# Decoding with two plane buffers and fewer drains, and staging buffers cut from two to one

**Trace summary.** One profiled execution on the slowest core, in us unless ns is written; L12 is line 12 of the kernel. 1 busy time (PEld: TensorE's weight loads), 2 busy tenths in 40 slices (PEclk: granted clock), 3 DMA queues, 4 the chain that ended last, 5 costly groups with the idle time before them and its releaser, 6 DMA issues. The chain is left out here.

```text
span 6959.1 us, 37120 instructions; the slowest of 8 cores (6912.9 to 6959.1 us)
## 1 busy us (share of the span) xinstructions
PE 2591.8 (37%) x11649; PEld 1090.5 (16%) x11649; DVE 4489.8 (65%) x4835; ACT 300.8 (4%) x394; POOL 388.6 (6%) x404
## 2 busy tenths in 40 slices
PE   0555444454445542005300012225444444434366
PEld 0222211222112211001100001002111111111122
DVE  0444555545554456857888878887888888887500
ACT  4000000000000000010000010000000000000000
POOL 0000000000000000000000000000000000000000
PEclk9676666777667775557655556667777777768699
DMA  5000000000000001120000020101111111114355
GB/s 215 21 22 22 21 22 26 28 21 22 21 32 22 22 15 38 42 99 28 20 18 23 18 73 23 60 23 61 52 49 52 50 48 52 49 41 140 107 200 202
DMA packets 86269, 365.04 MB, mean 52 GB/s; under 512 B 10870, under 2 KB 10870, under 8 KB 72758
## 3 DMA queue, kind: packets, MB, share of 16 engines
q1 hardware_dynamic: 56026, 252.82, 10.6%
q0 software_dynamic: 30048, 109.86, 4.5%
HBM read 286.61 MB, written 76.02 MB: 52 GB/s over the span
## 5 line engine op out<-in xcount | busy, mean ns | idle before, releaser
L150 DVE TENSOR_TENSOR wt<-wt,plane 128x2048 bf16<-128x2048 bf16 x1935 | 2370.5, 1225 | 145.8 <-issue 1.3
L148 DVE TENSOR_SCALAR plane<-gb,lutb 128x2048 bf16<-128x2048 bf16 x1935 | 1457.4, 753 | 154.7 <-issue 4.8
L829 PE MATMUL ps_g<-arena,w1sb 128*128 128x512 bf16 x1376 | 401.4, 457 | 878.8 <-DVE arena L862 792.8
L373 PE MATMUL ps_tr<-eye_sb,xn_bf 128*128 128x128 bf16 x512 | 64.7, 305 | 1386.9 <-DVE xn_bf L194 1356.7
L383 PE MATMUL ps_rot<-wk_bf,xnT_sb 128*128 128x512 bf16 x2048 | 544.3, 426 | 33.6 <-DVE xnT_sb L341 33.6
L956 PE MATMUL ps_d<-arena 128*128 128x512 bf16 x1376 | 346.6, 399 | 375.6 <-DMA arena<-w2h 356.9
L395 PE MATMUL ps_rot<-wv_bf,xnT_sb 128*128 128x512 bf16 x2048 | 479.8, 389 | 0.0
L345 DVE TENSOR_SCALAR K_sb<-ps_rot,dk_sb 128x512 bf16<-128x512 f32 x128 | 96.1, 751 | 519.4 <-PE ps_rot L386 519.4
L350 DVE CAST V_sb<-ps_rot 128x512 bf16<-128x512 f32 x128 | 88.5, 691 | 422.2 <-PE ps_rot L398 422.2
L829 PEld LDWEIGHTS ps_g<-arena,w1sb 128*128 128x128 bf16 x1376 | 153.2, 114 | 1120.0 <-issue 1019.9
L755 PE MATMUL ps_w<-arena 128*128 128x512 bf16 x512 | 142.0, 446 | 474.0 <-DVE arena L775 303.7
(11 more groups left out here) (83 smaller groups left out, 1327.6 us busy)
## 6 DMA issues: line engine op xcount, KB each, us to landing
arena<-w2h SPq DMA_DIRECT2D x172, 512.0 KB, 3.4
xt<-xb SPq DMA_DIRECT2D x32, 1024.0 KB, 4.8
gi<-g POOLq DMA_DIRECT2D x86, 256.0 KB, 3.9
w0h<-wt POOLq DMA_DIRECT2D x43, 512.0 KB, 3.0
w1h<-wt POOLq DMA_DIRECT2D x43, 512.0 KB, 3.0
w1sb<-w0h SPq DMA_DIRECT2D x43, 512.0 KB, 3.3
w2sb<-w1h SPq DMA_DIRECT2D x43, 512.0 KB, 4.3
w2h<-wt POOLq DMA_DIRECT2D x43, 512.0 KB, 3.1
```

The lines of the kernel that those rows point to most:

```text
L148: vector.tensor_scalar(plane[:], gb[:], float(v), lutb[:, v : v + 1], ALU.is_equal, ALU.mult)
L150: vector.tensor_tensor(wt[:], wt[:], plane[:], ALU.add)
L373: i = tensor.transpose(ps_tr[:, kk * 128 : (kk + 1) * 128], xn_bf[:, dc * 128 : (dc + 1) * 128], eye_sb[:])
L829: i = tensor.matmul(pg[:, h2 * 512 : (h2 + 1) * 512], w1sb[:, dc * 128 : (dc + 1) * 128], xnT_own[:, dc, h2 * 512 : (h2 + 1) * 512], start ...
```

**Starting point.**

| what | us |
|---|---|
| time, median of 2 runs (7022.53 to 7052.59) | 7037.56 |
| time of the profiled execution | 6960.66 |
| span of its slowest core | 6959.1 |
| VectorE busy | 4489.8 (65%) |
| TensorE matmuls busy | 2591.8 (37%) |
| ScalarE busy | 300.8 (4%) |
| VectorE's longest wait in the Q stage, for the first product | 76.2 |
| VectorE's longest wait in the output projection, for the first product | 25.5 |
| the first 16 copies of half tiles in the output projection, from the first start to the last end | 45.4 |

**Computes.**

```python
xn = layernorm(x)
# attention, 16 heads of 128
Q = relu(xn @ Wq.T + bq) * decay;  K = relu(xn @ Wk.T + bk) * decay;  V = xn @ Wv.T + bv
KV = einsum('bhnd,bhne->bhde', K, V);  Ksum = K.sum(axis=2)
Z = 1 / (einsum('bhnd,bhd->bhn', Q, Ksum) + 1e-6)
attn = (einsum('bhnd,bhde->bhne', Q, KV) * Z) @ Wo.T + bo
# feed-forward, 5504 inner columns, w = lut[idx]
h = silu(xn @ lut[gate_idx].T) * (xn @ lut[up_idx].T)
out = x + attn + h @ lut[down_idx].T
```

**Modification.** In `g_vec` the scaled comparisons write to `plane` and `plane2` in turn; the drain between an addition and the next comparison is gone, and the one between a comparison and its addition stays. The staging tiles `xtb1`, `xtb2` and `xtb5` become one each instead of two, so that each load waits until the tile has been read, and the four bf16 bias rows live only in the stages that use them. The biases of Q and of the output projection are now loaded in those stages, through the same single staging tile, instead of in the first block (where two DMAs and two copies fall away). Token tiles of the KV stage and the first weights keep two buffers.

```diff
@@ -142,12 +139,13 @@
             vector.wait_ge(s_gc, k + 1)
             if k > 0:
                 vector.wait_ge(s_go, 16 * k)
+            planes = [plane, plane2]
             vector.tensor_scalar(wt[:], gb[:], 0.0, lutb[:, 0:1], ALU.is_equal, ALU.mult)
             for v in range(1, 16):
+                vector.tensor_scalar(planes[v % 2][:], gb[:], float(v), lutb[:, v : v + 1],
+                                     ALU.is_equal, ALU.mult)
                 vector.drain()
-                vector.tensor_scalar(plane[:], gb[:], float(v), lutb[:, v : v + 1], ALU.is_equal, ALU.mult)
-                vector.drain()
-                vector.tensor_tensor(wt[:], wt[:], plane[:], ALU.add)
+                vector.tensor_tensor(wt[:], wt[:], planes[v % 2][:], ALU.add)
             i = vector.drain()
             inc(i, "s_gv", s_gv, 1)
 
...
@@ -447,10 +441,10 @@
             def _(sync):
                 bwait(sync)
                 for t in range(OT):
-                    if t >= 2:
-                        sync.wait_ge(s_ve, vB1(t - 2, 4))
-                    d = sync.dma_start(out=xtb1[t % 2][:], in_=xo[t * 128 : (t + 1) * 128, :])
-                    inc(d, f"s_x{t % 2}", s_xp[t % 2], 16)
+                    if t >= 1:
+                        sync.wait_ge(s_ve, vB1(t - 1, 4))
+                    d = sync.dma_start(out=xtb1[0][:], in_=xo[t * 128 : (t + 1) * 128, :])
+                    inc(d, "s_x0", s_xp[0], 16)
                 bdone(sync)
 
             @blk.scalar
...
@@ -523,7 +517,9 @@
 
         Q_sb = arena[:, 16384:32768].rearrange("p (a b) -> p a b", a=H)
         esB2 = contextlib.ExitStack()
-        xtb2 = [esB2.enter_context(nc.sbuf_tensor(f"xtb2_{i}", [128, D], F32)) for i in range(2)]
+        xtb2_0 = esB2.enter_context(nc.sbuf_tensor("xtb2_0", [128, D], F32))
+        xtb2 = [xtb2_0, xtb2_0]
+        bq_bf = esB2.enter_context(nc.sbuf_tensor("bq_bf", [1, D], BF16))
         wbig = arena[:, 32768:65536].rearrange("p (a b) -> p a b", a=DC)
         ps_q = [esB2.enter_context(nc.psum_tensor(f"ps_q{i}", [128, 512], F32)) for i in range(4)]
 
@@ -533,26 +529,30 @@
             @blk.sync
             def _(sync):
                 bwait(sync)
+                d = sync.dma_start(out=xtb2[0][0:1, :], in_=bq)
+                inc(d, "s_x0", s_xp[0], 16)
                 for dc in range(DC):
-                    if dc >= 2:
-                        sync.wait_ge(s_sc, SB2 + (dc - 2) + 1)
-                    d = sync.dma_start(out=xtb2[dc % 2][:], in_=wqT[dc * 128 : (dc + 1) * 128, :])
-                    inc(d, f"s_x{dc % 2}", s_xp[dc % 2], 16)
+                    sync.wait_ge(s_sc, SB2 + dc + 1)
+                    d = sync.dma_start(out=xtb2[0][:], in_=wqT[dc * 128 : (dc + 1) * 128, :])
+                    inc(d, "s_x0", s_xp[0], 16)
                 bdone(sync)
 
             @blk.scalar
             def _(scalar):
                 bwait(scalar)
+                scalar.wait_ge(s_xp[0], XB2[0] + 16)
+                i = scalar.copy(bq_bf[:], xtb2[0][0:1, :])
+                inc(i, "s_sc", s_sc, 1)
                 for dc in range(DC):
-                    scalar.wait_ge(s_xp[dc % 2], XB2[dc % 2] + 16 * (dc // 2 + 1))
-                    i = scalar.copy(wbig[:, dc, :], xtb2[dc % 2][:])
+                    scalar.wait_ge(s_xp[0], XB2[0] + 16 * (dc + 2))
+                    i = scalar.copy(wbig[:, dc, :], xtb2[0][:])
                     inc(i, "s_sc", s_sc, 1)
                 bdone(scalar)
 
             @blk.tensor
             def _(tensor):
                 bwait(tensor)
-                tensor.wait_ge(s_sc, SB2 + DC)
+                tensor.wait_ge(s_sc, SB2 + DC + 1)
                 u = 0
                 for qc in range(H):
                     for h2 in range(2):
...
@@ -706,7 +706,9 @@
 
         woacc = arena[:, 49152:65536].rearrange("p (a b) -> p a b", a=OT)
         esB5a = contextlib.ExitStack()
-        xtb5 = [esB5a.enter_context(nc.sbuf_tensor(f"xtb5_{i}", [128, 1024], F32)) for i in range(2)]
+        xtb5_0 = esB5a.enter_context(nc.sbuf_tensor("xtb5_0", [128, 1024], F32))
+        xtb5 = [xtb5_0, xtb5_0]
+        bo_bf = esB5a.enter_context(nc.sbuf_tensor("bo_bf", [1, D], BF16))
         wohalf = arena[:, 16384:32768].rearrange("p (a b) -> p a b", a=DC)
         ps_w = [esB5a.enter_context(nc.psum_tensor(f"ps_w{i}", [128, 1024], F32)) for i in range(2)]
 
@@ -716,27 +718,37 @@
             @blk.sync
             def _(sync):
                 bwait(sync)
+                d = sync.dma_start(out=xtb5[0][0:1, :], in_=bo[0:1, 0:1024])
+                inc(d, "s_x0", s_xp[0], 16)
+                sync.wait_ge(s_sc, SB5a + 1)
+                d = sync.dma_start(out=xtb5[0][0:1, :], in_=bo[0:1, 1024:2048])
+                inc(d, "s_x0", s_xp[0], 16)
                 for hf in range(2):
                     for dc in range(DC):
                         j = hf * DC + dc
-                        if j >= 2:
-                            sync.wait_ge(s_sc, SB5a + (j - 2) + 1)
-                        d = sync.dma_start(out=xtb5[j % 2][:],
+                        sync.wait_ge(s_sc, SB5a + j + 2)
+                        d = sync.dma_start(out=xtb5[0][:],
                                            in_=woT[dc * 128 : (dc + 1) * 128,
                                                    hf * 1024 : (hf + 1) * 1024])
-                        inc(d, f"s_x{j % 2}", s_xp[j % 2], 16)
+                        inc(d, "s_x0", s_xp[0], 16)
                 bdone(sync)
 
             @blk.scalar
             def _(scalar):
                 bwait(scalar)
+                scalar.wait_ge(s_xp[0], XB5a[0] + 16)
+                i = scalar.copy(bo_bf[0:1, 0:1024], xtb5[0][0:1, :])
+                inc(i, "s_sc", s_sc, 1)
+                scalar.wait_ge(s_xp[0], XB5a[0] + 32)
+                i = scalar.copy(bo_bf[0:1, 1024:2048], xtb5[0][0:1, :])
+                inc(i, "s_sc", s_sc, 1)
                 for hf in range(2):
                     for dc in range(DC):
                         j = hf * DC + dc
-                        scalar.wait_ge(s_xp[j % 2], XB5a[j % 2] + 16 * (j // 2 + 1))
+                        scalar.wait_ge(s_xp[0], XB5a[0] + 16 * (j + 3))
                         if hf == 1:
                             scalar.wait_ge(s_mm, MB5a + 8)
-                        i = scalar.copy(wohalf[:, dc, :], xtb5[j % 2][:])
+                        i = scalar.copy(wohalf[:, dc, :], xtb5[0][:])
                         inc(i, "s_sc", s_sc, 1)
                 bdone(scalar)
 
```

More of the change, by code:

```diff
@@ L84, in build @@
         epsat = es0.enter_context(nc.sbuf_tensor("epsat", [128, 1], F32))
[L85 to L88, removed]
         st = es0.enter_context(nc.sbuf_tensor("st", [128, 16], F32))
@@ L93, in build @@
         plane = es0.enter_context(nc.sbuf_tensor("plane", [128, D], BF16))
+        plane2 = es0.enter_context(nc.sbuf_tensor("plane2", [128, D], BF16))
         KV_sb = es0.enter_context(nc.sbuf_tensor("KV_sb", [128, H * 128], BF16))
@@ L208, in build @@
         ps_tr = esA.enter_context(nc.psum_tensor("ps_tr", [128, 1024], BF16))
+        bk_bf = esA.enter_context(nc.sbuf_tensor("bk_bf", [1, D], BF16))
+        bv_bf = esA.enter_context(nc.sbuf_tensor("bv_bf", [1, D], BF16))
         with nc.Block() as blk:
@@ L219, in _ @@
                 C["s_misc"] += 6 * 16
[L220 to L223, removed]
                 for j in range(32):
@@ L227, in _ @@
                     if j < 2:
-                        sync.wait_ge(s_sc, 4)
+                        sync.wait_ge(s_sc, 2)
                     else:
-                        sync.wait_ge(s_sc, 5 + (j - 2) + 1)
+                        sync.wait_ge(s_sc, 3 + (j - 2) + 1)
                     d = sync.dma_start(out=xt[j % 2][:], in_=src[dc * 128 : (dc + 1) * 128, :])
@@ L251, in _ @@
                 scalar.copy(bv_bf[:], xt[1][0:1, 0:D]).then_inc(s_sc, 1)
-                scalar.wait_ge(s_misc, 8 * 16)
-                scalar.copy(bq_bf[:], xt[0][0:1, 0:D]).then_inc(s_sc, 1)
-                scalar.copy(bo_bf[:], xt[1][0:1, 0:D]).then_inc(s_sc, 1)
                 scalar.copy(lut_b[:], lut_s[:]).then_inc(s_sc, 1)
-                C["s_sc"] += 5
+                C["s_sc"] += 3
                 for j in range(32):
@@ L427, in build @@
         esB1 = contextlib.ExitStack()
-        xtb1 = [esB1.enter_context(nc.sbuf_tensor(f"xtb1_{i}", [128, D], F32)) for i in range(2)]
+        xtb1_0 = esB1.enter_context(nc.sbuf_tensor("xtb1_0", [128, D], F32))
+        xtb1 = [xtb1_0, xtb1_0]
         xnb1 = arena[:, 16384:18432]
@@ L462, in _ @@
                         scalar.wait_ge(s_mm, mB1(t - 1, 2))
-                    i = ln_scalar_pre(scalar, xtb1[t % 2], xnb1)
+                    i = ln_scalar_pre(scalar, xtb1[0], xnb1)
                     inc(i, "s_sc", s_sc, 1)
@@ L476, in _ @@
                 for t in range(OT):
-                    vector.wait_ge(s_xp[t % 2], XB1[t % 2] + 16 * (t // 2 + 1))
-                    i = ln_vec_sum(vector, xtb1[t % 2])
```

(6 more changed lines are left out.)

**Estimate beforehand.** The prediction took VectorE, rebuilding 129 weight blocks, to bound nearly all of the kernel. From 7037.6 us, drains -305, start copies -6 and loads +103 us gave -208 us: about 6830 us, range 6775 to 6895.

**Outcome.** Change in run time: -4.1%.

| kernel | time, us (median, all runs) |
|---|---|
| before, 10 runs | 7005.99 (6931.15 to 7052.59) |
| changed, 12 runs | 6759.56 (6689.8 to 6854.83) |

The ratio changed/before is 0.9588, 95% interval 0.9539 to 0.9636: faster by 4.1% (3.6 to 4.6%). In some executions the cores of one die show a lower granted clock and end up to 2.5% later; the ratio above still counts some of these for the kernel before (6983.5 to 7024.9 us), and without them 6679.3 to 6693.8 us stand against 6930.6 to 6933.6 us, a ratio near 0.965.

A forecast was written before the change was run, and what follows sets the result against it.

The forecast's parts named there:

- the net gain: Whole kernel: 305 us from drains and 6 us at the start, less 103 us of load costs, gives 208 us.
- a base of 7037.6 us: Whole kernel: the time before the change, from which the forecast subtracted 208 us.
- what a drain costs: Decoded blocks: a removed drain saves the 75 to 80 ns gap and allows 0.08 us overlap, about 0.16 us.
- everything saved is exposed: Decoded blocks: nearly all of the 305 us saved on VectorE was expected to show in the kernel's time.
- The stage that normalises the core's own tokens: Own-token stage: 30 us of decoding behind each load, so the single staging tile loses nothing.
- the gain, by 20 us: Decoded blocks: 1935 removed drains at 0.16 us each save 305 us.
- the price of single staging: Q stage and output projection: slower loads through single tiles cost about 103 us in all.
- In the Q stage 58 us: Q stage: 16 weight tiles at 7.1 instead of 3.7 us cost 54 us, the bias 4 us.
- In the output projection 40 us: Output projection: first sixteen half tiles at 5 instead of 2.8 us cost 34 us, two bias pieces 6 us.
- The 5 us allowed for the second half of its weights: Output projection: the second half of weights was hidden with slack that just lasts; 5 us allowed.
- The two copies dropped at the start: Start of the kernel: two bias copies fewer, at 1.9 us a copy, save some 6 us.
- The fear on the other side: Decoded blocks: the remaining drain waits for two instructions and cancels the gain; kernel ends at about 7130 us.

**Why the prediction was wrong by a little.**

In short: with 1935 drains gone the kernel gained 325 us in decoding and at its start some 5 us more, and lost 84 to 88 us to slower weight loads: 247 us net on undisturbed cores. The prediction had this mechanism, sized the net gain at 208 us and subtracted it from a base of 7037.6 us that was itself 32 us too high.

**Right: what bounds the kernel and what a drain costs.** The prediction said that VectorE bounds the kernel, and that a missing drain saves both the gap behind it and the overlap that undrained neighbours have. The main cause of the measured gain is the removal of 15 of 31 drains in each of 129 decoded blocks. VectorE's instructions there start 0.07 to 0.08 us after the end of the one before when a drain lies between them, and 0.08 us before that end when none does. A value of the table took 2.133 us and now takes 1.965, so a drain is worth 0.168 us, and 1935 of them 325 us. With all drains put back into the changed kernel, and nothing else, core 3 took 7007.9 us instead of 6677.8: 330.1 us. With 903 of the 1935 put back it took 6827.0 us: 149.2 us, or 0.165 us each (0.176 on the mean of the eight cores). That the second plane carries the gain is refuted by the first of these: it had both planes and took 1.0155 times the time of the kernel before.

Two statements of the Trainium skill bear on this. The Trainium skill (VectorE: DVE Perf Modes, section "The DRAIN you can't avoid") says that the next instruction does not start until the pipeline is empty, that one which is not held starts earlier, and that leaving out the semaphores between chained instructions saves nothing. No run here timed semaphores; for an explicit drain instruction the measured 0.168 us decides, and an undrained instruction did start 0.08 us before the recorded end of the one in front. The Trainium skill (Perfetto Trace Analysis, section "Optimizing Scalar/DVE Operations") says that part of a VectorE instruction's recorded time, the acknowledgement of its write, overlaps the next instruction; that undrained records overlap by 0.08 us in this trace agrees with it in kind, though no run here shows what the overlapping part consists of.

**Right: everything saved is exposed.** The prediction expected nearly all of the saving to show. From stage to stage the time of core 3 moved by the number of decoded blocks times 2.52 us, with the load costs where they apply, to within some 5 us: 43 blocks in the gate and up stage gave 106.1 us of 108.4. Its last stretch, the down product with six blocks, gave 6.9 of 15.1 us, but 13.7 on the mean of cores 0 to 3. The stage that normalises the core's own tokens was forecast to lose nothing by its single tile, and did not: VectorE's one wait for a token tile there was 10.4 us before and 8.9 after.

**Mis-sized: the gain, by 20 us.** The forecast took 0.16 us for a drain, the gap and the overlap rounded; it measured 0.168. The comparison's record also shrank from 753 to 746 ns, which no row of the kernel before could show for this instruction.

**Mis-sized: the price of single staging, 103 us forecast, 84 to 88 measured.** In the Q stage 58 us were forecast and 46 to 50 measured. The estimate charged sixteen tiles with 3.4 us more each. Its step of 7.1 us held 0.3 us for two handshakes, which no row showed; the measured step is 1.9 us of copy and some 4.95 us between copies, with load and handshakes in it. Fifteen steps went from 3.73 to 6.85 us, 46.8 us in all; the bias took 5.3 us (from its issue at 2928.1 to that of the first tile at 2933.4), but the first tile reached its copy in 4.9 us instead of 6.9: 46.8 + 5.3 - 2.0 = 50.1 us. In the output projection 40 us were forecast and 37 to 38 measured. The 5 us allowed for the second half of its weights did not come. The two copies dropped at the start were put at 6 us; VectorE's first normalised tile came 5.4 us earlier on the mean of the eight cores (157.0 against 162.4), though no run changed this alone.

**The steps that failed: the base and the net gain.** The sum began at 7037.6 us, the median of the only two executions then known, though the profiled execution of the same kernel had taken 6960.7 us. Ten executions give 7006.0, 32 us lower. The net gain was put at 208 us, the two mis-sized terms above 35 to 39 us too low; the medians lie 246 us apart. 32 + 38 = 70 us is the whole distance from 6830 to 6760. With either of the two mended, a range of the same width would have held the time. The fear on the other side, that the remaining drain would take back what the removed one gave, was unfounded: it costs 77 ns an addition (148.6/1935), as before.

**The size of the gain in per cent.** The ratio over the executions is 0.9588 (0.9539 to 0.9636), the spans of cores 0 to 3 in the profiled executions give 6673.2/6920.2 = 0.964, and the fastest executions 0.964. The ratio lies lower because executions of the kernel before spread from 6931 to 7053 us; that part of it is not the work of the change, and that the medians lie as far apart as the spans of cores 0 to 3 is partly luck.

**What to carry to other kernels.**

On VectorE a drain between two instructions that don't depend on each other cost twice what the idle column shows (0.168 us against 0.075 to 0.080), since it also prevented the overlap that undrained neighbours have; a second scratch tile in alternation can make it superfluous. Look in the trace for any undrained pair of the same engine and compare its start-to-start time with its record. Before a staging buffer is halved to pay for the tile, see which engine already waits for those loads: here 84 to 88 us of 325 went back that way, and with two tiles again in the Q stage and the output projection the changed kernel was 62 to 68 us faster.

**What was not expected of the hardware.**

- A drain that two instructions precede costs no more than one that a single instruction precedes: the additions wait 145.8/1935 = 75 ns behind it before, 148.6/1935 = 77 ns after.
- The recorded length of the same instruction depends on what is in front of it: on the mean the scaled comparison is 753 ns behind a drain, 746 ns without one, and 749 ns where seven of its fifteen drains are back.
